# Moving the eviction of the queries ahead of ScalarE's masked keys and of the exponential

**Profile.** One profiled execution on the slowest core, in us unless ns is written; L12 is line 12 of the kernel. 1 busy time (PEld: TensorE's weight loads), 2 busy tenths in 40 slices (PEclk: granted clock), 3 DMA queues, 4 the chain that ended last, 5 costly groups with the idle time before them and its releaser, 6 DMA issues.

```text
span 292.3 us, 5941 instructions
## 1 busy us (share of the span) xinstructions
PE 268.4 (92%) x2376; PEld 172.8 (59%) x2376; DVE 196.5 (67%) x351; ACT 120.0 (41%) x282; POOL 92.6 (32%) x97
## 2 busy tenths in 40 slices
PE   2399989999899999999999999899976989999995
PEld 2335269834348957589274896664433966653753
DVE  0868898427579798989378987899799313523211
ACT  4003620751093986039093283901963024013620
POOL 0860053900192353006072062900193007800000
PEclk9999999999999999999999999999999999999999
DMA  7999999999407000610086100007976771144011
GB/s 263 191 213 359 398 188 196 344 221 214 94 1 146 0 2 36 147 38 0 2 181 147 38 2 2 0 2 300 273 170 164 161 169 38 54 99 103 36 38 72
DMA packets 21835, 37.30 MB, mean 128 GB/s; under 512 B 7344, under 2 KB 7344, under 8 KB 21424
## 3 DMA queue, kind: packets, MB, share of 16 engines
q1 hardware_dynamic: 20848, 33.19, 45.9%
q10 hardware_dynamic: 960, 3.74, 3.6%
HBM read 32.72 MB, written 4.19 MB: 126 GB/s over the span
## 4 chain that ended last, share of the span: by engine, by line
PE 72%; DVE 11%; ACT 6%; issue 4%; DMA 4%; SPq 1%; DVEq 0%; ACTq 0%
PE acc L672 26%; PE acc L624 9%; PE acc L729 6%; PE acc L701 4%; PE acc L522 3%; ACT km L826 3%; PE acc L754 3%; PE acc L630 3%; DMA xim<-scratch 3%; PE acc L543 3%; DVE pblk L1253 2%; PE acc L656 2%; PE acc L661 2%; PE acc L642 2%; DMA chs<-in_chain_s 1%
## 5 line engine op out<-in xcount | busy, mean ns | idle before, releaser
L1009 POOL TENSOR_TENSOR km<-kT,const 128x1024 f32<-128x1024 f32 x16 | 33.1, 2067 | 50.9 <-ACT kT L815 26.3
L1253 DVE STREAM_TRANSPOSE pblk<-S 32x512 f32<-32x512 f32 x64 | 45.0, 703 | 1.2
L826 ACT ACTIVATE km<-kT,const 128x128 f32<-128x128 f32 x128 | 38.4, 396 | 15.9 <-PE acc L701 15.9
L672 PE MATMUL acc<-cH,wH 128*128 128x256 f32 x128 | 36.6, 286 | 0.5 <-DVE cL L1216 0.5
L672 PE MATMUL acc<-cL,wH 128*128 128x256 f32 x128 | 36.2, 283 | 0.0
L672 PE MATMUL acc<-cH,wL 128*128 128x256 f32 x128 | 36.2, 283 | 0.0
L729 PE MATMUL acc<-woT,oT 128*128 128x512 f32 x64 | 29.2, 599 | 1.9 <-ACT oT L900 1.9
L854 ACT ACTIVATE o_t<-acc,beta,d4c 128x512 f32<-128x512 f32 x16 | 11.6, 774 | 34.7 <-PE acc L630 22.1
L672 PEld LDWEIGHTS acc<-cH,wH 128*128 128x128 f32 x128 | 24.5, 192 | 1.4 <-DVE cL L1216 1.0
L672 PEld LDWEIGHTS acc<-cL,wH 128*128 128x128 f32 x128 | 24.6, 192 | 0.0
L672 PEld LDWEIGHTS acc<-cH,wL 128*128 128x128 f32 x128 | 24.5, 192 | 0.0
(11 more groups left out here) (191 smaller groups left out, 559.8 us busy)
## 6 DMA issues: line engine op xcount, KB each, us to landing
xim<-in_x SPq DMA_DIRECT2D x32, 256.0 KB, 10.2
xim<-scratch SPq DMA_DIRECT2D x32, 256.0 KB, 4.5
wqkvT<-in_w_qkvT SPq DMA_DIRECT2D x4, 768.0 KB, 15.7
xres<-in_x SPq DMA_DIRECT2D x8, 256.0 KB, 14.2
scratch<-xres SPq DMA_DIRECT2D x8, 256.0 KB, 5.4
out<-yout SPq DMA_DIRECT2D x8, 256.0 KB, 2.0
cwb<-in_chain_w SPq DMA_DIRECT2D x2, 800.0 KB, 15.0
woT<-in_w_outT SPq DMA_DIRECT2D x1, 1024.0 KB, 14.6
```

The source lines that it names most:

```text
L672: product = mm(out_, stationary[x_][:, s], moved, start=n_ == 0, stop=last and n_ == 3 * PH - 1, skip_group_check=not last)
L826: last = af(km[:, t, h, :], kT[:, t, place(g), :], ACT.Copy, scale=const[:, C_MASK + h:C_MASK + h + 1])
L1009: tt(km[:, t], kT[:, t, place(g), :].unsqueeze(1).broadcast_to((128, 8, 128)), mask, ALU.mult).then_inc(km_ready[t], 1)
L1253: last = v.transpose(pblk[q, half_, :, 32 * b:32 * b + 32], S[q, g % 2, 512 * half_:512 * half_ + 512].rearrange("p (h k) -> p h k", k=C))
```

**Starting point.**

| | before |
|---|---|
| time, median of 3 runs | 294.69 us (294.61 to 295.16) |
| profiled execution, its own time | 294.1 us |
| span in the profile | 292.3 us |
| TensorE busy | 268.4 us, 92% |
| VectorE busy | 196.5 us, 67% |
| ScalarE busy | 120.0 us, 41% |
| GpSimd busy | 92.6 us, 32% |
| chain that ended last | PE 72%, DVE 11%, ACT 6%, issue 4%, DMA 4% |

**Reference program.**

```python
qkv = jnp.einsum('bsd,od->bso', x, w_qkv) + b_qkv      # x: output of the first chain
q, k, v = jnp.split(qkv, 3, axis=-1)                    # 32 heads of 16
scores = jnp.einsum('bqhd,bkhd->bhqk', q, k) * scale
scores = jnp.where(causal, scores + alibi, -1e9)
attn = softmax(scores, axis=-1)
out = jnp.einsum('bhqk,bkhd->bqhd', attn, v)
x = x + jnp.einsum('bsd,od->bso', out, w_out) + b_out
```

**Modification.** In each of the three later pairs (groups 2 and 3, 4 and 5, 6 and 7), `QE` moves to directly behind `QK`. In pair 2 it had stood behind `KM` and `EX.1`, in the other two behind `KM` alone. `QE` and `KM` have work on ScalarE only, and no PSUM bank of their own, so the streams of the other engines and the use of the banks stay as they are.

```diff
-        order += ... + of(0, "SC.0 KM.1 EX.0 V.1 AP.4 NT.0 FX.4 SC.1 QK.2 KM.2 EX.1 QE.2 PV.0 NT.1")
-        order += of(0, "SC.2 KM.3 OUT.0 V.2 PV.1 EX.2 NT.2 TR.4 TR.5 OUT.1 SC.3 V.3 PV.2 EX.3 NT.3 QK.4 KM.4 QE.4 OUT.2 AP.6 FX.6")
+        order += ... + of(0, "SC.0 KM.1 EX.0 V.1 AP.4 NT.0 FX.4 SC.1 QK.2 QE.2 KM.2 EX.1 PV.0 NT.1")
+        order += of(0, "SC.2 KM.3 OUT.0 V.2 PV.1 EX.2 NT.2 TR.4 TR.5 OUT.1 SC.3 V.3 PV.2 EX.3 NT.3 QK.4 QE.4 KM.4 OUT.2 AP.6 FX.6")
         order += of(0, "SC.4 KM.5 PV.3 EX.4 NT.4 V.4 TR.6 TR.7 OUT.3 SC.5 V.5 PV.4 EX.5 NT.5") + of(1, "XE.0")
-        order += of(0, "QK.6 KM.6 QE.6 OUT.4") + of(1, "E1.0") + of(0, "SC.6 KM.7") + ...
+        order += of(0, "QK.6 QE.6 KM.6 OUT.4") + of(1, "E1.0") + of(0, "SC.6 KM.7") + ...
```

More of the change, by code:

```diff
@@ L312, in build @@
         order += of(1, "PB.0") + of(0, "QK.0 QE.0 KM.0") + of(1, "R3.0") + of(0, "V.0 AP.2 FX.2") + of(1, "R2.0 R3.1")
-        order += of(0, "TR.2 TR.3") + of(1, "R1.0 R2.1 R1.1") + of(0, "SC.0 KM.1 EX.0 V.1 AP.4 NT.0 FX.4 SC.1 QK.2 KM.2 EX.1 QE.2 PV.0 NT.1")
-        order += of(0, "SC.2 KM.3 OUT.0 V.2 PV.1 EX.2 NT.2 TR.4 TR.5 OUT.1 SC.3 V.3 PV.2 EX.3 NT.3 QK.4 KM.4 QE.4 OUT.2 AP.6 FX.6")
+        order += of(0, "TR.2 TR.3") + of(1, "R1.0 R2.1 R1.1") + of(0, "SC.0 KM.1 EX.0 V.1 AP.4 NT.0 FX.4 SC.1 QK.2 QE.2 KM.2 EX.1 PV.0 NT.1")
+        order += of(0, "SC.2 KM.3 OUT.0 V.2 PV.1 EX.2 NT.2 TR.4 TR.5 OUT.1 SC.3 V.3 PV.2 EX.3 NT.3 QK.4 QE.4 KM.4 OUT.2 AP.6 FX.6")
         order += of(0, "SC.4 KM.5 PV.3 EX.4 NT.4 V.4 TR.6 TR.7 OUT.3 SC.5 V.5 PV.4 EX.5 NT.5") + of(1, "XE.0")
-        order += of(0, "QK.6 KM.6 QE.6 OUT.4") + of(1, "E1.0") + of(0, "SC.6 KM.7") + of(1, "E2.0") + of(0, "PV.5 EX.6 V.6") + of(1, "E3.0")
+        order += of(0, "QK.6 QE.6 KM.6 OUT.4") + of(1, "E1.0") + of(0, "SC.6 KM.7") + of(1, "E2.0") + of(0, "PV.5 EX.6 V.6") + of(1, "E3.0")
         order += of(0, "NT.6 OUT.5 V.7") + of(1, "E4.0") + of(0, "SC.7") + of(1, "AP.0 FX.0") + of(0, "PV.6 EX.7") + of(1, "LH.0")
```

**Outcome.** New time over old: 1.021, so slower.

| | before | after |
|---|---|---|
| time, median of 4 runs each | 294.93 us (294.61 to 296.69) | 301.14 us (300.27 to 303.37) |
| ratio | | 1.021, 95% interval 1.0141 to 1.0279 |
| profiled execution, its own time | 294.1 us | 301.37 us |
| span in the profile | 292.3 us | 299.5 us |
| TensorE, ScalarE busy | 268.4, 120.0 us | 271.6, 120.7 us |

A forecast was written before the change was run, and what follows sets the result against it. VectorE was taken to pace the kernel where the change first acts, its softmax sums waiting for ScalarE's exponential and then releasing TensorE's next projection. Sum: 294.7 + 5.3 + 0.4 = 300.4 us, range 298.8 to 301.4.

The forecast's parts named there:

- The stall and its size: Pair 2 on ScalarE: masked keys wait for the last query bank, run to 106.9, exponential to 107.8 us, 5.75 us later.
- Who hands it on: Pair 2: VectorE already waited 2.04 us for the exponential, so its normalising slides by the whole 5.75 us.
- The term that missed: Next exponential after pair 2's: VectorE waited 1.00 us for it; an estimated 0.45 us is given back, net +5.3 us.
- The other pairs: Pair 4: cost 0, absorbed by ScalarE's 6.90 us idle time; pair 6: last quarter of the scores waits, +0.4 us.

**Why the prediction was right, and which term missed.**

The prediction was 300.4 us, with a range of 298.8 to 301.4 and a chance of 0.93 for slower; 301.14 us was measured, against 294.93 before. The main cause of the measured slowdown is a stall in ScalarE's in-order stream in the second pair of groups (groups 2 and 3). With the evictions of the queries in front, ScalarE stands still until TensorE has projected the last query bank (two waits of 2.04 and 2.03 us), and so 16 copies of masked keys (4.8 us) no longer run in the shadow of that projection. They end 5.7 us later, and so does the exponential behind them. With this pair alone reordered the projection of the next pair came 5.72 us later, of 5.88 for the whole change; with the other two pairs alone reordered it did not move.

- **The stall and its size.** It was said that the exponential would end 5.75 us later. It started 5.74 us later. The query banks were put 2.84 and 5.74 us behind the second key bank and came 2.88 and 5.76 us behind it. (The rule given for them, a quarter of the projection's 11.78 us for each bank, makes 2.95 and 5.90 us, so the figures written were better than the rule.) The Trainium skill, PSUM — Partial Sum Buffer, "Engine vs sequencer instructions", calls ScalarE's queue strict FIFO; the trace agrees, as no masked key starts in the 4.07 us of the two waits though its operand is there.
- **Who hands it on.** The prediction said that VectorE paces the kernel there: it already waited 2.04 us for that exponential, so it slides by the whole. This route is real and nearly enough by itself: with the exponential alone made 4.94 us late, and TensorE's scores and output product not late, the next projection was 4.55 us late. But it is not the only route, and in neither kernel the one that ended last. The masked keys and, behind the exponential in ScalarE's list, the copy of the attention output are late too; TensorE's scores and output product wait for them, and the second exponential waits for what follows on TensorE. With the exponential 0.89 us earlier than before and only the masked keys and that copy late, the projection still came 3.90 us late. In the traces of both kernels the chain that ended last goes by TensorE, and VectorE had some 0.5 us to spare. The prediction did not have this second route. That it is so nearly as long as the first was not worked out either: that leaving it out cost the forecast only half a microsecond is luck.
- **The term that missed.** The prediction took 0.45 us as given back, since VectorE's wait of 1.00 us for the second exponential would shrink. It stayed 1.03 us, because the route by TensorE grew as much as the one by VectorE. The late keys and the late copy leave TensorE with gaps of 0.94, 1.27 and 1.28 us; behind the second of them the granted clock fell to half (1.2 GHz), its mean over the 6.3 us behind the third was 0.59, and the output product took 6.23 us where 3.70 were seen before. The second exponential stands behind this work. With TensorE kept busy through the gaps the clock stayed at full speed (2.4 GHz), the product took 3.67 us, the wait fell to 0.53 us and the second exponential waited for VectorE. So this lower clock costs at most 0.5 us, not the 2.5 us by which the product is longer. VectorE's normalising product, 0.10 us longer, adds the rest: 5.74 + 0.10 + 0.03 = 5.87 us, where 5.3 was forecast and 5.88 measured.
- **The other pairs.** Cost 0 was said for the pair of groups 4 and 5 and 0.4 us for that of 6 and 7. Measured with only these two reordered: 0, and 0.56 us up to VectorE's scaling. ScalarE's idle time before the next convolution output took the first (2.60 us left of 6.90); in the other the last quarter of the scores waited for the last masked keys, as said.

Why the whole profile shows 7.2 us more of span and not 6.5 (5.88 and 0.58 us up to the scores of group 6): 0.52 us lie ahead of anything that the change touches, and 0.19 us behind the scores of group 6 were not followed up.

**What to carry to other kernels.**

Before an eviction is moved forward in an in-order engine's list, look up when its bank is filled. Work whose operand is ready should fill the time in which the bank is still being computed; here 4.8 us of copies lost their shadow for the sake of an eviction that TensorE waited 0.56 us for. And when one late piece feeds two engines, take each route to the next common point by itself: repairing one (here the exponential first) gave back only 2 of 5.9 us.

**What the runs showed of the hardware.**

**A VectorE product and a GpSimd product exclude each other.** The same VectorE instruction (128x1024, both inputs in SBUF) takes 1.22 us alone. Beside GpSimd's 128x1024 product, which takes 1.90 us alone, it took:

| kernel | GpSimd's product started | VectorE's product | longer by |
|---|---|---|---|
| whole change | 1.66 us earlier | 1.32 us | 0.10 us |
| groups 2 and 3 alone reordered | 1.32 us earlier | 1.66 us | 0.44 us |
| whole change, TensorE kept busy | 0.90 us earlier | 2.08 us | 0.86 us |
| before, at 133 us of its trace | 0.78 us earlier | 2.20 us | 0.98 us |
| queries between masked keys and exponential | 0.08 us earlier | 2.90 us | 1.68 us |

In each row the start and the loss add up to 1.76 us, a little under GpSimd's 1.90 us, as if VectorE waited for GpSimd's end and then ran at full pace; and GpSimd's two products, one behind the other, took 4.73 us in place of 3.87. The other way round, in the trace of before at 172 us, VectorE's product started 0.24 us ahead: it took 1.23 us, and GpSimd's two again 4.73. That fits the Trainium skill, SBUF — State Buffer, "Who interferes with whom", where a VectorE `tensor_tensor` with both inputs in SBUF contends with GpSimd's reads and the second one to issue blocks until the first ends. Moving ScalarE's queries thus made a VectorE product up to 1.68 us longer, only by when it and GpSimd's product start.

**Short gaps of TensorE went ahead of half the clock.** In the changed kernel TensorE's scores had gaps of 0.94 and 1.27 us between pieces of 0.6 to 1.1 us; the granted clock was 1.00 up to 107 us of the trace, 0.89 from 107 to 108, just behind the second gap, and 0.50 from 108 to 109.4, before the third gap (1.28 us) was over. The output product behind it ran for the most part at half the clock (mean 0.59) and took 6.23 us. It took 5.91 us with only groups 2 and 3 reordered and 4.78 us with the exponential put first, both with such gaps; with the gaps filled, and in all four kernels without them, it took 3.67 to 3.70 us at a clock of 1.00. The Trainium skill, TensorE: Matmul & The Clock Gate, "What's actually happening", ties the clock to how busy TensorE has been of late, which these runs bear out.
